# Score pairs over key halves of one map, logits copied out between the maxima, and a quarter of the output product in front of the transposes

## The edit

Four things change. (1) Scores: a pair of matmuls that occupies the two halves of TensorE's rows was (map 0, map 1) for one half of the keys; now it is (first 512 keys, last 512 keys) of one map. The six matmuls of map 0 come first, with their own wait and signal, and then those of map 1. For this the queries stand in both partition halves, in two buffers for each slot, and a group's q and k are loaded by 16 transfers in place of 8. (2) VectorE copies logits and positions out of PSUM between the two maxima; position sums (`pos_k`) go from the first turn of a group to the fourth; `bn_stats` goes from the end of the second turn to the third. (3) ScalarE's exponential of the logits goes from between the two exponentials of the second turn to the end of the first. (4) The first quarter of the output product stands in front of the transposes of the difference map. To make room, `wo_raw` shares memory with `raw[:, 1]`.

```diff
-    DIFF, TURN, LOW, VALUE, BACK, SQUARE, OUT, GATE, ROUTE, HIT, PLACE, SLOT = 1, 2, 3, 6, 9, 10, 24, 28, 30, 31, 32, 36
+    DIFF, TURN, LOW, VALUE, BACK, SQUARE, OUT, GATE, ROUTE, HIT, PLACE, SLOT = 1, 2, 3, 6, 9, 10, 24, 28, 30, 31, 32, 35
     VALUE_TILES = [(0, 1, 2, 3), (4, 5, 6), (7,)]
     HALF_TILES = TILES // 2
-    LOADS_QK = 8
+    LOADS_QK = 16
...
-        q_buf = [views[i].rearrange("p (l c) -> p l c", l=2) for i in range(2)]
-        k_buf = [views[2 + i].rearrange("p (l c) -> p l c", l=2) for i in range(2)]
+        q_more = [st.sbuf(f"q_more{i}", [P, 2 * CHUNK], F32R) for i in range(2)]
+        q_buf = [[q.rearrange("p (l c) -> p l c", l=2) for q in (views[i], q_more[i][:])] for i in range(2)]
+        k_buf = [views[2 + i].rearrange("p (s l c) -> p s l c", s=2, l=2) for i in range(2)]
...
-        wo_raw = st.sbuf("wo_raw", [P, KD, DIM])
+        wo_raw = raw[:, 1].rearrange("p t h d -> p t (h d)")
...
+            for half in range(2):
+                keys = slice(half * CHUNK, half * CHUNK + CHUNK)
                 for ri in range(2):
-                    at = s * HALF + ri * FREQ
-                    sp.dma_start(q_buf[i][at : at + FREQ].bitcast(F32), q_parts[b, :, ri, src, own].rearrange("l f t -> f l t")).then_inc(qk_in[i], DMA)
-                    sp.dma_start(k_buf[i][at : at + FREQ].bitcast(F32), k_parts[b, :, ri, src, :].rearrange("l f t -> f l t")).then_inc(qk_in[i], DMA)
+                    at = half * HALF + ri * FREQ
+                    for s in range(2):
+                        src = slice((2 * h + s) * FREQ, (2 * h + s + 1) * FREQ)
+                        sp.dma_start(q_buf[i][s][at : at + FREQ].bitcast(F32), q_parts[b, :, ri, src, own].rearrange("l f t -> f l t")).then_inc(qk_in[i], DMA)
+                        sp.dma_start(k_buf[i][at : at + FREQ, s].bitcast(F32), k_parts[b, :, ri, src, keys].rearrange("l f t -> f l t")).then_inc(qk_in[i], DMA)
...
+                if piece == 1 and live(mode, jl, OUT):
+                    pe_product(pe, b, jl, 0, 1)
...
                 if piece == 1 and live(mode, jl, OUT):
-                    pe_product(pe, b, jl)
+                    pe_product(pe, b, jl, 1, KD)
...
             q_cols = slice(t * P, t * P + P)
             for s in range(2):
                 wait_past(pe, exp_done[s], j)
-            for half in range(2):
-                cols = slice(half * CHUNK, half * CHUNK + CHUNK)
                 for m, (q_part, k_part) in enumerate(((0, 0), (0, 1), (1, 0))):
-                    for s in range(2):
-                        rows = slice(s * HALF, s * HALF + HALF)
-                        last = nc.tensor.matmul(ps_s[s][:, cols], q_buf[q % 2][rows, q_part, q_cols], k_buf[q % 2][rows, k_part, cols], start=m == 0, stop=m == 2)
-                        if half == 1 and m == 2:
-                            last.then_inc(s_done[s], 1)
+                    for half in range(2):
+                        rows = slice(half * HALF, half * HALF + HALF)
+                        last = nc.tensor.matmul(
+                            ps_s[s][:, half * CHUNK : half * CHUNK + CHUNK], q_buf[q % 2][s][rows, q_part, q_cols],
+                            k_buf[q % 2][rows, s, k_part, :], start=m == 0, stop=m == 2)
+                last.then_inc(s_done[s], 1)
...
-        def pe_product(pe, b, jl):
+        def pe_product(pe, b, jl, first, end):
             n, _, _ = tile(b, jl, OUT)
             pe.wait_ge(weight_step, 3)
             pe.wait_ge(at_lo_done, n + 1)
-            for e in range(KD):
+            for e in range(first, end):
                 last = split_product(nc, ps_m[:], (heads_t[0][:, e, :], heads_t[1][:, e, :]), (wo[0][:, e, :], wo[1][:, e, :]), e == 0, e == KD - 1)
-            last.then_inc(y_done, 1)
+            if end == KD:
+                last.then_inc(y_done, 1)
...
                 if live(mode, jl, 0):
-                    exp(act, b, jl, 0)
-                if piece == 1 and live(mode, jl, GATE):
-                    act.wait_ge(lmax_done, n)
-                    wait_past(act, route_step, ROUTE_STEPS * (n - 1))
-                    nc.scalar.activation(score_exp[:], routed[:, LOGITS], ACT.Exp, bias=logit_max[:], accum_out=score_sum[:]).then_inc(score_done, 1)
-                if live(mode, jl, 0):
-                    exp(act, b, jl, 1)
+                    for s in range(2):
+                        exp(act, b, jl, s)
...
+                if piece == 0 and live(mode, jl, GATE):
+                    act.wait_ge(lmax_done, n)
+                    wait_past(act, route_step, ROUTE_STEPS * (n - 1))
+                    nc.scalar.activation(score_exp[:], routed[:, LOGITS], ACT.Exp, bias=logit_max[:], accum_out=score_sum[:]).then_inc(score_done, 1)
...
                 if piece == 2 and live(mode, jl, OUT):
+                    dve.wait_ge(sum_done, n + 1)
+                    nc.vector.bn_stats(stats[:], summed[:]).then_inc(stats_done, 1)
                     dve.wait_ge(stats_done, n + 1)
                     wait_past(dve, ln_done, n)
                     dve.sem_inc(held, 1)
                     nc.vector.bn_aggr(mean_var[:], stats[:]).then_inc(mv_done, 1)
                 if live(mode, jl, 0):
                     row_max(dve, b, jl, 0)
-                    row_max(dve, b, jl, 1)
-                if piece == 0 and live(mode, jl, SLOT):
-                    dve.wait_ge(hit_pos_done, tile(b, jl, SLOT)[0] + 2)
-                    nc.vector.tensor_reduce(pos_k[:], hit_pos[:], AX.X, ALU.add).then_inc(pos_k_done, 1)
                 if piece == 0 and live(mode, jl, GATE):
                     read_routed(dve, n - 1, live(mode, jl, PLACE))
                 elif piece == 0 and live(mode, jl, PLACE):
                     read_last_positions(dve)
+                if live(mode, jl, 0):
+                    row_max(dve, b, jl, 1)
                 if piece == 2 and live(mode, jl, ROUTE):
...
+                if piece == 3 and live(mode, jl, PLACE):
+                    see_mask(dve)
                 if piece == 3 and live(mode, jl, HIT):
                     dve_hit(dve, b, jl)
-                    h, at, _ = tile(b, jl, HIT)
-                    dve.wait_ge(route_step, ROUTE_STEPS * h + 3)
-                    dve.wait_ge(entry_free, h + 1)
-                    nc.vector.tensor_scalar(entry[at % QT][:, :, 1], top_val[:, 0:TOPK], score_inv[:], None, ALU.mult).then_inc(route_step, 1)
                 if piece == 1 and live(mode, jl, OUT):
                     dve.wait_ge(y_done, n + 1)
                     dve.wait_ge(x_loaded[k % 2], DMA * (pair + 1))
                     wait_past(dve, x1_done, n)
                     nc.vector.tensor_tensor(summed[:], ps_m[:], x_in[k % 2][:], ALU.add).then_inc(sum_done, 1)
-                    dve.wait_ge(sum_done, n + 1)
-                    nc.vector.bn_stats(stats[:], summed[:]).then_inc(stats_done, 1)
                 if piece == 3 and live(mode, jl, OUT):
                     dve.wait_ge(xt_hi_done, n + 1)
                     nc.vector.tensor_tensor(x1_t[:, 1], ps_m[:].rearrange("p (h t) -> p h t", t=P), x1_t[:, 0].bitcast(F32), ALU.subtract).then_inc(xt_lo_done, 1)
-                if piece == 3 and live(mode, jl, PLACE):
-                    see_mask(dve)
+                if piece == 3 and live(mode, jl, SLOT):
+                    dve.wait_ge(hit_pos_done, tile(b, jl, SLOT)[0] + 2)
+                    nc.vector.tensor_reduce(pos_k[:], hit_pos[:], AX.X, ALU.add).then_inc(pos_k_done, 1)
+                if piece == 3 and live(mode, jl, HIT):
+                    h, at, _ = tile(b, jl, HIT)
+                    dve.wait_ge(route_step, ROUTE_STEPS * h + 3)
+                    dve.wait_ge(entry_free, h + 1)
+                    nc.vector.tensor_scalar(entry[at % QT][:, :, 1], top_val[:, 0:TOPK], score_inv[:], None, ALU.mult).then_inc(route_step, 1)
...
+                    if final and k == TILES - 2:
+                        pool.wait_ge(normed_done, TILES_ALL)
+                        pool.sem_inc(sh.z_free, TT)
...
         def pool_hit_pos(pool, n):
             pool.wait_ge(routed_done, n + 2)
             pool.wait_ge(hit_step, HIT_STEPS * (n + 1))
-            pool.wait_ge(pos_k_done, n + 1)
+            wait_past(pool, pos_k_done, n)
...
             pool.wait_ge(chosen_done, n + 1)
-            pool.wait_ge(pos_k_done, n + 2)
+            pool.wait_ge(pos_k_done, n + 1)
```

More of the change, by code:

```diff
@@ L649, in load_qk @@
             own = slice(th * CHUNK, th * CHUNK + CHUNK)
-            for s in range(2):
-                src = slice((2 * h + s) * FREQ, (2 * h + s + 1) * FREQ)
+            for half in range(2):
+                keys = slice(half * CHUNK, half * CHUNK + CHUNK)
                 for ri in range(2):
-                    at = s * HALF + ri * FREQ
-                    sp.dma_start(q_buf[i][at : at + FREQ].bitcast(F32), q_parts[b, :, ri, src, own].rearrange("l f t -> f l t")).then_inc(qk_in[i], DMA)
```

(23 more changed lines are left out.)

## The computation

```python
q = _apply_rope((x @ wq.T).reshape(b, t, NH2, HALF), cos, sin).transpose(0, 2, 1, 3)   # NH2 = 8, HALF = 64
k = _apply_rope((x @ wk.T).reshape(b, t, NH2, HALF), cos, sin).transpose(0, 2, 1, 3)
v = (x @ wv.T).reshape(b, t, H, 2 * HALF).transpose(0, 2, 1, 3)                         # H = 4
probs = jax.nn.softmax(jnp.einsum('bhtd,bhsd->bhts', q, k) / SCALING, axis=-1)
probs = probs.reshape(b, H, 2, t, t)
diff = probs[:, :, 0] - lam * probs[:, :, 1]
attn = jnp.einsum('bhts,bhsd->bhtd', diff, v)
attn = attn * jax.lax.rsqrt(jnp.mean(attn * attn, axis=-1, keepdims=True) + EPS)
attn = (attn * subln_weight).transpose(0, 2, 1, 3).reshape(b, t, e) @ wout.T
x1 = _layernorm(x + attn)
scores = jax.nn.softmax(x1 @ gate_w.T, axis=-1)
gate_vals, idx = jax.lax.top_k(scores, TOPK)                                            # TOPK = 6
pos = jnp.take_along_axis(jnp.cumsum(onehot, axis=0) - 1, fe[:, None], axis=1)[:, 0]    # place of each token in its expert's buffer
# then: routed and shared feed-forward networks of x1, their sum with x1, a second layernorm
```

## Where the time went without the edit

| | before |
|---|---|
| time, median of 3 runs | 3486.84 us (3482.38 to 3492.18) |
| the profiled execution: its time / its span | 3488.26 us / 3486.5 us |
| busy, TensorE / VectorE / ScalarE / GpSimd | 3214.8 / 2489.2 / 1950.5 / 1313.0 us |
| in 900 to 1300 us of the span (attention), the same | 377.74 / 366.29 / 318.41 / 254.26 us of 400 |
| granted clock, DMA share, GB/s in that stretch | 1.00, 0.61, 161 |
| one row maximum (128 x 1024) / one exponential (128 x 1024), mean | 1213 / 1115 ns |

### Profiler output for the unedited kernel

One profiled execution on the slowest core, in us unless ns is written; L12 is line 12 of the kernel. 1 busy time (PEld: TensorE's weight loads), 2 busy tenths in 40 slices (PEclk: granted clock), 3 DMA queues, 4 the chain that ended last, 5 costly groups with the idle time before them and its releaser, 6 DMA issues. The chain is left out here.

```text
span 3486.5 us, 57165 instructions
## 1 busy us (share of the span) xinstructions
PE 3214.8 (92%) x17154; PEld 2546.8 (73%) x17154; DVE 2489.2 (71%) x3749; ACT 1950.5 (56%) x3427; POOL 1313.0 (38%) x2153
## 2 busy tenths in 40 slices
PE   8999995899999999999999997859999999999998
PEld 6888883567667776767767675648888878888876
DVE  6767775799899898989999896325555555555544
ACT  2222223788788787878788785314444444444434
POOL 0000000026666666666666666642222222222222
PEclk9999996999999999999999999989999999999999
DMA  6666666456566665656566565236777777777775
GB/s 247 223 228 224 223 227 174 113 139 176 156 164 161 158 168 156 168 153 175 156 164 162 158 167 168 95 99 193 213 207 210 208 210 217 210 206 218 215 247 205
DMA packets 339104, 641.55 MB, mean 184 GB/s; under 512 B 39008, under 2 KB 137888, under 8 KB 335024
## 3 DMA queue, kind: packets, MB, share of 16 engines
q1 hardware_dynamic: 301152, 574.51, 53.8%
q0 software_dynamic: 34112, 47.45, 7.5%
q10 hardware_dynamic: 3600, 16.78, 1.2%
HBM read 422.90 MB, written 215.94 MB: 183 GB/s over the span
## 5 line engine op out<-in xcount | busy, mean ns | idle before, releaser
L987 DVE TENSOR_REDUCE att_neg_max<-att_ps_s 128x1 f32<-128x1024 f32 x512 | 599.9, 1213 | 54.5 <-PE att_ps_s L760 54.3
L877 ACT ACTIVATE sh_plain_room<-att_ps_s,att_neg_max 128x1024 f32<-128x1024 f32 x512 | 570.2, 1115 | 120.0 <-DVE att_neg_max L987 96.8
L760 PE MATMUL att_ps_s<-sh_room 64*128 64x512 f32 x3072 | 439.6, 419 | 73.3 <-ACT sh_plain_room L877 38.7
L1075 POOL DMA_INDIRECT slots<-att_entry,att_slot x384 | 394.6, 1028 | 155.0 <-issue 99.9
L760 PEld LDWEIGHTS att_ps_s<-sh_room 64*128 64x128 f32 x3072 | 285.9, 190 | 184.1 <-issue 143.2
L86 PE MATMUL exp_ps_ab<-sh_room 128*128 128x512 f32 x792 | 322.9, 408 | 13.7 <-DVE exp_z L220 8.6
L923 DVE SCALAR_TENSOR_TENSOR sh_plain_room<-sh_plain_room,att_weight 128x1024 f32<-128x1024 f32 x256 | 326.3, 1275 | 0.0
L716 PE MATMUL att_ps_t<-att_ident,sh_plain_room 128*128 128x128 f32 x2048 | 296.4, 279 | 27.7 <-ACT sh_room L815 18.7
L1598 POOL DMA_INDIRECT total<-exp_ye,exp_rows x64 | 107.4, 1679 | 555.8 <-ACT exp_ye L1467 442.4
L88 PE MATMUL exp_ps_ab<-sh_room 128*128 128x512 f32 x792 | 311.3, 393 | 0.0
L87 PE MATMUL exp_ps_ab<-sh_room 128*128 128x512 f32 x792 | 310.8, 392 | 0.0
(11 more groups left out here) (279 smaller groups left out, 7984.2 us busy)
## 6 DMA issues: line engine op xcount, KB each, us to landing
sh_plain_room<-in_w_t SPq DMA_DIRECT2D x64, 1408.0 KB, 6.3
sh_room<-k_parts SPq DMA_DIRECT2D x260, 256.0 KB, 5.3
sh_room<-v_parts SPq DMA_DIRECT2D x64, 1024.0 KB
sh_room<-q_parts SPq DMA_DIRECT2D x260, 128.0 KB, 4.8
v_parts<-proj_v_out SPq DMA_DIRECT2D x64, 512.0 KB, 3.3
x_parts<-att_x_t SPq DMA_DIRECT2D x64, 512.0 KB, 2.9
sh_plain_room<-in_w_t SPq DMA_DIRECT2D x64, 512.0 KB, 4.3
sh_room<-x_parts SPq DMA_DIRECT2D x15, 2048.0 KB, 12.7
```

The source lines that it names most:

```text
L760: last = nc.tensor.matmul(ps_s[s][:, cols], q_buf[q % 2][rows, q_part, q_cols], k_buf[q % 2][rows, k_part, cols], start=m == 0, stop=m == 2)
L877: nc.scalar.activation(prob[s][i][:], ps_s[s][:], ACT.Exp, bias=neg_max[:, s, i : i + 1], accum_out=total).then_inc(exp_done[s], 1)
L987: nc.vector.tensor_reduce(neg_max[:, s, i : i + 1], ps_s[s][:], AX.X, ALU.max, negate=True).then_inc(max_done[s], 1)
L1075: nc.gpsimd.indirect_dma_start(slots, bass.IndirectOffsetOnAxis(ap=slot[four][:, c : c + 1], axis=0), entry[four][:, c, :], None, bounds_c ...
```

## Expected

The prediction took VectorE's waits for TensorE, 1.20 us a group, to bound the attention loop. Two thirds would go: 0.8 x 64 = 51 us, 3487 - 51 = 3436 us, range 3395 to 3478.

## Measured

Change in run time: +0.92%.

| | before | after |
|---|---|---|
| time, median (4 runs each) | 3484.82 us (3482.38 to 3492.18) | 3518.34 us (3515.15 to 3521.69) |
| ratio, 95% interval | | 1.0092 (1.0079 to 1.0104) |
| span of the profiled execution | 3486.5 us | 3513.1 us |
| start of the 25th difference map | 722.55 us | 701.86 us |
| start of the last (256th) difference map | 2132.72 us | 2165.38 us |

The change costs 0.9%, about 33 us. The last two lines, from the starts of VectorE's operation that makes a difference map, show that this is a difference of two larger terms: the first 24 turns are 20.7 us faster, and what follows is 53.4 us slower.

The account below looks back on a forecast made before the run.

Parts of the forecast that it names:

- TensorE's waits bound the group, 1.20 us of them could go and two thirds would (51 us): Attention loop: VectorE waits 1.20 us a group for TensorE's output product and scores; two thirds goes over 64 groups, 51 us.
- The term of 0.8 us a group: Attention loop: two thirds of VectorE's 1.20 us wait a group goes, 0.8 x 64 = 51 us.
- The ring of scores, maxima and exponentials binds: Twelve score matmuls (1.65 us), two maxima (2.34 us), two exponentials, next scores; first map ready about 0.8 us sooner ends its binding.
- No VectorE work is removed, only moved, so the floor is 22.1 us a group: Attention loop: VectorE keeps all its work, so a group of four turns cannot fall below about 22.1 us.
- Logits read between the maxima end TensorE's wait in front of the head transposes: Reading the logits between the maxima ends TensorE's 32.4 us wait there, 0.65 us a group.
- the strongest way to a loss: Logit reads, about 0.5 us, delay second maximum, exponential and scores; pairs bring nothing: 32 us, 3519 us; chance of slower 0.07.
- The early quarter product fills a stall: TensorE in the attention loop: the early quarter of the output product fills a stall; no size of its own given.
- The larger loads cost nothing: q into both partition halves, 0.5 MB more a group, 16 issues for 8, a whole group's time to land: nothing.

## Afterwards

### Why the prediction was wrong

The forecast was 51 us faster, 3436 us; the kernel became 33 us slower. The main cause of the loss is that work was moved on VectorE as if moving were free. In the new order two operations of GpSimd, its normalisation and its product of hits and positions, run beside VectorE's small weight operation. All of them read two tensors from SBUF, and VectorE's stands until GpSimd's is done: the weight operation's mean rose from 236 to 402 ns, 0.66 us in a group of four turns. With that operation alone written with one SBUF tensor and two scalars the kernel took 3491.7 us, 27 us less than the changed one. The second cause is at the six edges between batches. TensorE pauses a second time there, and the granted clock stays at 0.50 for 7 to 10.5 us, so an edge group takes 31.0 us in place of 26.5 us (27 us in all). With 64 instructions that do nothing put ahead of TensorE's attention stream, and no other difference to the changed kernel, the second pause was gone and the kernel took 3504.3 us. With both taken away it took 3467.4 us, faster than before. The third cause is the early reading of the logits: with that alone put back the kernel took 3500.2 us, 18 us less. Against this stood a smaller gain than was forecast: the score pairs alone, which had the second pause too, made the kernel 11 us faster than before.

- *TensorE's waits bound the group, 1.20 us of them could go and two thirds would (51 us).* The mechanism is right for the scores alone, and the size is not. With the score pairs alone VectorE's wait for scores fell from 28.2 to 4.2 us over 58 groups, 0.4 us a group, and a steady group became about 0.3 us shorter (most of them from about 23.95 to 23.6 us). The larger part of the 1.20 us was the wait for the output product. The forecast put it on the same ring of scores, maxima and exponentials, which no row showed, and it stayed (44.0 us before, 47.6 us with the pairs alone). The term of 0.8 us a group should have been 0.3.
- *The ring of scores, maxima and exponentials binds.* It bound most where nobody priced it, in the first 24 turns, where the other work has not begun. The 25th difference map starts 20.7 us sooner (19.9 us with the pairs alone), and the first five turns fell from 6.67 to 5.13 us each. Most of that went with TensorE's clock: the granted clock there was 0.71 before and 1.00 after, and a turn of the kernel before at full clock took 5.41 us. The forecast treated all 64 groups alike and had no term for the clock.
- *No VectorE work is removed, only moved, so the floor is 22.1 us a group.* This is the step that failed. The number of operations was kept and their duration was not: 93 of 221 weight operations ended only together with one of GpSimd's, and most steady groups went from about 23.95 to 24.79 us in place of falling.
- *Logits read between the maxima end TensorE's wait in front of the head transposes.* They do, and it was worth nothing: with the copies put back behind both maxima that wait returned and the kernel took 3500.2 us, 18 us less than the changed one. The copies push back the second maximum and its exponential, which the forecast had named as the strongest way to a loss: 32 us, 3519 us, if the pairs brought nothing. The pairs brought 11 us and this path cost 18 us, so that 3519 us lies next to the measured 3518.3 us is luck.
- *The early quarter product fills a stall.* It made one of 0.9 us a group, in front of it, and took none away that counted: with the whole product behind the transposes again, steady groups were the same to 0.01 us, and the kernel took 3510.6 us, which is not clear of the noise of the changed kernel's 3518.3 us.
- *The larger loads cost nothing.* Nothing speaks against it. The DMA share rose from 0.62 to 0.72, and the kernel with the pairs and all their loads alone was 11 us faster than before, at 3473.4 us. The loads by themselves were not tried.
- *The edges between batches* had no term in the sum. They hold 27 us of the loss. With the pairs alone they already took 30.1 to 31.0 us, so this part came with the new instructions of the score loop. The 64 instructions that do nothing removed the second pause, so it depends on where the loop's instructions lie, not on what they do.

The parts add up roughly. The pairs alone stand 11 us under the kernel before, the whole change 33 us over it. Of these 45 us the blocked weight operation is 27 and the copies between the maxima 18, each as measured by taking it out of the changed kernel alone. The two were not taken out together, each is good to some microseconds, and that they fill the 45 us exactly is not shown to be more than chance: the idle instructions and the weight operation gained 14 and 27 us alone and 51 us together. Which of the moved VectorE operations brought GpSimd beside the weight operation, and what ScalarE's moved exponential did, was not tested. How the pauses take hold of the clock for so long, and why eight steady groups fell to half clock with the idle instructions alone, was not isolated.

### What to carry to other kernels

Before moving a small VectorE operation, look at what GpSimd does at the new place and which of the two read SBUF twice: a move can change durations on both engines, and an operation of one column can stand for longer than it works. An idle row in front of an engine is worth its length only if the engine is on the path; TensorE's wait for the logits looked like 0.65 us a group, and the order that removed it cost 18 us. In a kernel with a hardware loop, read the loop's edge as a stage of its own, before and after, since instructions added ahead of it can move a pause in or out.

### What the runs showed of the hardware that was not expected

- VectorE's weight operation with two SBUF tensors ended together with a GpSimd operation that reads two (0.75 us in place of 0.22; 1.63 us at an edge). With one SBUF tensor and two scalars it took 0.27 us in the middle of the same GpSimd operation. GpSimd's normalisation was lengthened too, from 1.04 to 1.60 us, where it started inside VectorE's difference map.
- TensorE stood for 1.65 to 1.99 us at each loop edge in the kernels before and after, and for 1.36 to 2.11 us a second time some instructions later in the kernel after; 64 instructions ahead of the loop removed the second. By the Trainium skill ("Runtime: NRT & Kernel Launch", section "Instruction fetch mechanics") instructions are fetched in blocks, in sequence and ahead of use, and a taken branch whose target lies outside the blocks held makes the engine wait for the target's block. The moved pause agrees with it, though no row shows a fetch.
- After the two pauses of the kernel after the granted clock was 0.50 for 7 to 10.5 us, at every edge. After the single pause of the kernel before it fell at one of six edges, for 3.5 us (from 1151.5 us), and with the 64 instructions ahead it also fell in eight steady groups, for 3 to 3.5 us each, right behind a wait of 0.92 us.
